# Unused matmuls behind every step, projection pieces in other slots, biases with 128 rows, and the last chunk's masks made by two engines

### Which function is being tuned?

```python
xp = jnp.einsum('bld,de->ble', x, Wx)          # x: (2, 512, 128)
def step(h, xt):
    h_new = jnp.tanh(xt + h @ Wh)
    return (h_new, h_new)
_, hs = jax.lax.scan(step, h0, jnp.swapaxes(xp, 0, 1))
...
router_logits = s @ Wr + br                    # s: the states hs, 8 experts
onehot = jax.nn.one_hot(jnp.argmax(router_logits, axis=-1), 8)
h = jax.nn.gelu(jnp.einsum('bsd,edh->bseh', s, W1) + b1, approximate=False)   # h: 384 wide
y = jnp.einsum('bseh,ehd->bsed', h, W2) + b2
out = x + jnp.einsum('bsed,bse->bsd', y, onehot)
```

### Which lines change?

A function `keep_busy` issues matmuls whose results nobody reads. They stand behind every slot's work, with 208 to 560 columns by the kind of slot, and go to unused columns of the masks' bank, or of the other projection bank in slots 2 to 4; 2048 and 768 columns stand in the tail. The four projection pieces move from slots 3 to 6 to slots 1, 4, 5 and 6. The bias matmuls and the transposed one-hot get 128 rows, the added ones zero. For the last chunk ScalarE makes `mask_one`, `onehotT` and `mask_up`, VectorE makes `hm_hi` straight from the masks in PSUM, and `gm_hi` comes before `g_lo`. Some waits of VectorE and TensorE ahead of chunk 1 move to the places that need them.

```diff
@@ -48,13 +50,26 @@
 S_STORE = 2
 
 
+
 QUARTERS = 4
-S_XP, S_XC = 3, 7
+S_XP, S_XC = (1, S_HM, S_HM + 1, S_HM + 2), 7
 S_XP0, S_XC0 = C - 5, C - 1
 S_IDENT = 2
 PIECE = 256
 PIECES = E * H // PIECE
 LOADS = 3
+
+
+def fill_behind(c, s):
+
+    if c == 0:
+        return 560 if s < S_XP0 else 400
+    if s == 0:
+        return 480
+    return 208 if s == S_HM else 256
+
+
+FILL_ROUTING, FILL_MASKING = 2048, 768
 S_W1 = 4
 S_W2 = S_W1 + PIECES
 S_B = S_W2 + PIECES
...
-        b_sb = sb("b_sb", [64, H + D])
+        b_sb = sb("b_sb", [128, H + D])
...
-        b_part = sb("b_part", [64, H + D], F16)
+        b_part = sb("b_part", [128, H + D], F16)
...
-        onehot = sb("onehot", [128, 2, 32], BF16)
-        onehotT = sb("onehotT", [64, N], BF16)
+        onehot = sb("onehot", [128, 4, 32], BF16)
+        onehotT = sb("onehotT", [128, N], BF16)
...
         stored = [sem(f"stored_{q}") for q in range(2)]
 
...
             own = (s - S_W1) % PIECES
             return slice(own * PIECE, (own + 1) * PIECE)
 
-        def mask_of(half):
-            return (mask[:, 0:HALF * N], z[:, 0, 0:HALF * N])[half].rearrange("p (e n) -> p e n", n=N)
+        def mask_of(c, half):
+            second = z[:, 0, 0:HALF * N] if c < LAST else early_flat
+            return (mask[:, 0:HALF * N], second)[half].rearrange("p (e n) -> p e n", n=N)
 
         def load_part(i, parts):
             return slice(i * E * H // parts, (i + 1) * E * H // parts)
...
                 act.wait_ge(xp_made, 1 + QUARTERS * c)
                 nc.scalar.mul(xp16[:, q, :], pre[:, q, 0:N], 1 / PRE).then_inc(xp16_ready, 1)
 
+            def last_masks():
+
+                act.wait_ge(mask_made, 2 * LAST + 2)
+                nc.scalar.mul(mask_one[:, HALF:E, :], mask_of(LAST, 1), 1.0).then_inc(mask_one_ready, 1)
+                act.wait_ge(hm_ready, 3 * LAST + 1)
+                nc.scalar.mul(mask_one[:, 0:HALF, :], mask_of(LAST, 0), 1.0).then_inc(mask_one_ready, 1)
+                act.wait_ge(onehotT_made, LAST + 1)
+                nc.scalar.mul(onehotT[:, :], z[:, 1, 128:128 + N], UP).then_inc(onehotT_ready, 1)
+                act.wait_ge(mask_one_ready, 2 * LAST + 2)
+                nc.scalar.mul(mask_up[:, :, :], mask_one[:, :, :], UP).then_inc(mask_up_ready, 2)
+
             def ffn_slot(c, s):
-                for half in range(2):
+                if c == LAST and s == S_MASK + 1:
+                    last_masks()
+                for half in range(2 if c < LAST else 0):
                     if s == S_MASK + 1 + half:
                         experts = slice(half * HALF, (half + 1) * HALF)
                         act.wait_ge(mask_made, 2 * c + half + 1)
-                        nc.scalar.mul(mask_up[:, experts, :], mask_of(half), UP).then_inc(mask_up_ready, 1)
+                        nc.scalar.mul(mask_up[:, experts, :], mask_of(c, half), UP).then_inc(mask_up_ready, 1)
                 for k in range(KB):
                     if s == S_GELU[k]:
                         act.wait_ge(z_made, KB * c + k + 1)
-                        nc.scalar.activation(g_hi[:, k, :], z[:, k % 2, 0:N], ACT.Gelu, scale=1 / FFN_SCALE)
+                        nc.scalar.activation(g_hi[:, k, :], z[:, k % 2, 0:N], ACT.Gelu, scale=1 / FFN_SCALE)\
+                          .then_inc(g_hi_ready, 1)
                         nc.scalar.activation(g[:, k, :], z[:, k % 2, 0:N], ACT.Gelu, scale=1 / FFN_SCALE)\
                           .then_inc(g_ready, 1)
 
...
             def ffn_slot(c, q, s):
                 chunk_hi = hi[:, q:q + 1, :, :].rearrange("p o b s -> p o (b s)")
                 chunk_lo = lo[:, q:q + 1, :, :].rearrange("p o b s -> p o (b s)")
+                if c == 0 and s == 0:
+                    dve.wait_ge(br_ready, 1)
                 if s == 0:
                     dve.wait_ge(logits_made, c + 1)
                     nc.vector.tensor_tensor_reduce(out=logit[:, :], in0=z[0:N, 1, 64:64 + E], in1=br_up[:, :],
@@ -361,7 +396,16 @@
                     nc.vector.tensor_scalar(onehot[0:N, 0:2, 0:E],
                                             cand[:, :].rearrange("p (o e) -> p o e", o=1).to_broadcast([N, 2, E]),
                                             first[:, 0:1], None, ALU.is_equal).then_inc(onehot_ready, 1)
-                for half in range(2):
+                if c == LAST and s == S_HM:
+                    for half in range(2):
+                        experts = slice(half * HALF, (half + 1) * HALF)
+                        dve.wait_ge(mask_made, 2 * c + 1 + half)
+                        if half:
+                            dve.wait_ge(mask_one_ready, 2 * c + 1)
+                        nc.vector.scalar_tensor_tensor(hm_hi[:, experts, :], mask_of(c, half), UP,
+                                                       chunk_hi.to_broadcast([D, HALF, N]), ALU.mult, ALU.mult)\
+                          .then_inc(hm_ready, 1)
+                for half in range(2 if c < LAST else 0):
                     if s == S_HM + half:
                         experts = slice(half * HALF, (half + 1) * HALF)
                         dve.wait_ge(mask_up_ready, 2 * c + half + 1)
...
                     dve.wait_ge(mask_one_ready, 2 * c + 2)
                     nc.vector.tensor_tensor(hm_lo[:, :, :], mask_one[:, :, :], chunk_lo.to_broadcast([D, E, N]),
                                             ALU.mult).then_inc(hm_ready, 1)
-                elif s == S_HM + 3:
+                elif s == S_HM + 3 and c < LAST:
                     dve.wait_ge(onehotT_made, c + 1)
-                    nc.vector.tensor_scalar(onehotT[:, :], z[0:64, 1, 128:128 + N], UP, None, ALU.mult)\
+                    nc.vector.tensor_scalar(onehotT[:, :], z[:, 1, 128:128 + N], UP, None, ALU.mult)\
                       .then_inc(onehotT_ready, 1)
                 for k in range(KB):
-                    if s == S_GELU[k]:
+
+                    if s == S_GELU[k] + (c == LAST):
                         dve.wait_ge(g_ready, KB * c + k + 1)
                         low_part(g_lo[:, k, :], g[:, k, :], g_hi[:, k, :], 1 + k).then_inc(g_lo_ready, 1)
-                    elif s == S_GELU[k] + 1:
+                    elif s == S_GELU[k] + (c < LAST):
+                        if c == LAST:
+                            if k == 0:
+                                dve.wait_ge(mask_up_ready, 2 * c + 2)
+                            dve.wait_ge(g_hi_ready, KB * c + k + 1)
                         nc.vector.tensor_tensor(gm_hi[:, k, :, :], mask_up[:, :, :],
                                                 g_hi[:, k:k + 1, :].to_broadcast([128, E, N]), ALU.mult)\
                           .then_inc(gm_ready, 1)
...
                           .then_inc(gm_ready, 1)
 
             def add_residual(c, q):
+                if c == 1:
+                    dve.wait_ge(x_loaded, 16)
                 dve.wait_ge(y_made, c + 1)
                 dve.wait_ge(stored[q], 8 * (c - q))
                 nc.vector.scalar_tensor_tensor(y_sb[:, q, :], y[:, 0:N], 1 / FFN_SCALE, x_of(c), ALU.mult, ALU.add)\
...
                     dve.wait_ge(wr_cast, 1)
                     rest(Wr_pair[:, 1, :], Wr_sb, PRE, Wr_pair[:, 0, :]).then_inc(wr_split, 1)
                     nc.vector.tensor_scalar(br_up[:, :], br_sb, PRE, None, ALU.mult).then_inc(br_ready, 1)
-            dve.wait_ge(x_loaded, 16)
-            dve.wait_ge(br_ready, 1)
             for c in range(1, NCH):
                 q = c % 2
                 for s in range(C):
...
                     return nc.tensor.matmul(columns(pre, q, s), weights, state_part, start=False, stop=True,
                                             skip_group_check=True)
 
-                if s == 0:
+                if s == 0 or t == 1:
                     pe.wait_ge(xp16_ready, t // C + 1)
                 if t > 1:
                     pe.wait_ge(e_ready, t - 1)
-                else:
-                    pe.wait_ge(xp16_ready, 1)
-                    pe.wait_ge(h_ready, 1)
                 nc.tensor.matmul(early[:, 0, :], ident_up[:, :], columns(xp16, q, s), start=True, stop=False)
-                pe.wait_ge(h_ready, t)
+
+                if t > 1:
+                    pe.wait_ge(h_ready, t)
                 rounded = head[:, :] if t > 1 else columns(hi, 0, 0)
                 nc.tensor.matmul(early[:, 0, :], Wh_pair[:, 0, :], rounded, start=False, stop=True)\
                   .then_inc(early_made, 1)
...
                     add_state(Wh_pair[:, i, :], columns(hi, *before(q, s)))
                 pe.wait_ge(lo_ready, t)
                 add_state(Wh_low[:, :], columns(lo, *before(q, s))).then_inc(summed, 1)
+
+            def keep_busy(bank, left, start=True):
+                stream = Wh_pair[:, :, :].rearrange("p i d -> p (i d)")
+                while left > 0:
+                    n = min(left, 2 * D)
+                    nc.tensor.matmul(bank[:, 2 * N:2 * N + n], Wh_low[:, :], stream[:, 0:n], start=start, stop=True,
```

(39 more changed lines are left out.)

### What does the profiler show before the change?

One profiled execution on the slowest core, in us unless ns is written; L12 is line 12 of the kernel. 1 busy time (PEld: TensorE's weight loads), 2 busy tenths in 40 slices (PEclk: granted clock), 3 DMA queues, 4 the chain that ended last, 5 costly groups with the idle time before them and its releaser, 6 DMA issues.

```text
span 349.6 us, 13839 instructions
## 1 busy us (share of the span) xinstructions
PE 333.0 (95%) x5239; PEld 284.4 (81%) x5239; DVE 170.4 (49%) x1442; ACT 214.7 (61%) x1711; POOL 1.1 (0%) x15
## 2 busy tenths in 40 slices
PE   4789999999999999999999999999999999999987
PEld 3568888888888888888888888888888888887866
DVE  2774545354454445445354454444445353554544
ACT  5986566565666656566565666656666665666641
POOL 1000000000000000000000000000000000000000
PEclk9999999999999999999999999999999999999999
DMA  7500000000000000000000000000000000000000
GB/s 255 200 0 3 3 6 3 2 8 3 6 3 7 2 2 8 2 6 4 6 4 3 7 2 7 3 2 7 2 7 3 6 3 5 6 4 6 2 6 6
DMA packets 4321, 5.34 MB, mean 15 GB/s; under 512 B 2656, under 2 KB 2912, under 8 KB 4256
## 3 DMA queue, kind: packets, MB, share of 16 engines
q1 hardware_dynamic: 4112, 4.40, 3.9%
q10 hardware_dynamic: 144, 0.07, 0.1%
HBM read 3.94 MB, written 0.52 MB: 13 GB/s over the span
## 4 chain that ended last, share of the span: by engine, by line
PE 88%; ACT 7%; DVE 3%; issue 1%; DMA 1%
PE z L502 20%; PE y L512 19%; PE early L473 17%; PE pre L460 15%; PE pre L455 5%; PE early L470 4%; PE z L485 2%; ACT hi L257 2%; PE mask L529 2%; ACT state L251 1%; DVE onehot L361 1%; ACT W_pair L287 1%; ACT W_pair L291 1%; PE z L529 1%; PE z L520 1%
## 5 line engine op out<-in xcount | busy, mean ns | idle before, releaser
L257 ACT ACTIVATE hi<-early 128x2 f16<-128x2 f32 x511 | 91.3, 179 | 122.7 <-PE early L473 119.4
L330 DVE CUSTOM_DVE_ANT_0 lo<-state,hi 128x2 f16<-128x2 f32 x512 | 85.7, 167 | 162.6 <-ACT state L251 131.8
L470 PE MATMUL early<-xp,ident_up 128*128 128x2 f16 x511 | 97.2, 190 | 7.2 <-ACT xp L267 0.6
L460 PE MATMUL pre<-hi,Wh_pair 128*128 128x2 f16 x1022 | 98.9, 167 | 0.0
L460 PE MATMUL pre<-lo,Wh_low 128*128 128x2 f16 x511 | 94.0, 184 | 0.0
L473 PE MATMUL early<-head,Wh_pair 128*128 128x2 f16 x510 | 92.5, 181 | 0.3
L253 ACT ACTIVATE head<-pre 128x2 f16<-128x2 f32 x511 | 86.8, 170 | 0.0
L251 ACT ACTIVATE state<-pre 128x2 f32<-128x2 f32 x512 | 80.9, 158 | 0.7 <-PE pre L545 0.7
L473 PEld LDWEIGHTS early<-head,Wh_pair 128*128 128x128 f16 x510 | 54.8, 108 | 28.4 <-ACT head L253 0.2
L460 PEld LDWEIGHTS pre<-hi,Wh_pair 128*128 128x128 f16 x1022 | 71.4, 109 | 0.0
L512 PE MATMUL y<-gm_hi,W_pair 128*128 128x64 f16 x768 | 70.0, 233 | 0.0
(11 more groups left out here) (68 smaller groups left out, 241.0 us busy)
## 6 DMA issues: line engine op xcount, KB each, us to landing
W_sb<-in_W_dram SPq DMA_DIRECT2D x3, 512.0 KB, 6.4
W_sb<-in_W_dram SPq DMA_DIRECT2D x6, 256.0 KB, 7.3
out_dram<-y_sb SPq DMA_DIRECT2D x16, 32.0 KB, 1.5
x_sb<-in_xT_dram SPq DMA_DIRECT2D x1, 480.0 KB, 8.1
b_sb<-in_bias_dram SPq DMA_DIRECT2D x1, 128.0 KB, 7.9
head_x_sb<-in_head_x_dram SPq DMA_DIRECT2D x1, 96.0 KB, 2.1
head_h_sb<-in_head_h_dram ACTq DMA_DIRECT2D x1, 65.0 KB, 2.3
small_sb<-in_small_dram SPq DMA_DIRECT2D x1, 8.0 KB, 7.5
```

The source lines that it names most:

```text
L257: nc.scalar.activation(columns(hi, q, s), early[:, 0, :], ACT.Tanh, scale=1 / PRE).then_inc(e_ready, 1)
L330: return nc.vector.tensor_tensor_reduce(out=out, in0=v, in1=v_hi, scale=UP, scalar=0.0, op0=ALU.subtract, op1=ALU.max, accum_out=extreme[: ...
L460: return nc.tensor.matmul(columns(pre, q, s), weights, state_part, start=False, stop=True, skip_group_check=True)
L470: nc.tensor.matmul(early[:, 0, :], ident_up[:, :], columns(xp16, q, s), start=True, stop=False)
```

### What were the times without the change?

| | |
|---|---|
| median of 3 runs | 352.0 us (351.5 to 352.22) |
| the profiled execution: its own time | 351.76 us |
| its span | 349.6 us |
| PE busy | 333.0 us, 95% |
| PEld (weight loads) busy | 284.4 us, 81% |
| ACT busy | 214.7 us, 61% |
| DVE busy | 170.4 us, 49% |
| granted clock | 1.000 |
| chain of waits | PE 88%, ACT 7%, DVE 3% |

### Did it help?

New time over old: 1.0028, so close to no change.

| | before | changed |
|---|---|---|
| median of 20 runs each | 352.21 us (351.48 to 352.83) | 353.06 us (351.17 to 354.53) |
| ratio, 95% interval | | 1.0028 (1.0017 to 1.0039) |
| the profiled execution: its own time, its span | 351.76 us, 349.6 us | 354.17 us, 352.0 us |
| first state to last state (the loop) | 333.50 us | 337.17 us |
| last state to the last `y_sb` (the tail) | 9.56 us | 7.62 us |

The kernel became slower by 0.3%. The two parts moved in opposite directions: the loop took 3.7 us more and the tail 1.9 us less. The profiled execution of the changed kernel lies 1.1 us above its median.

What follows compares the result with a forecast made beforehand. The prediction took the kernel to be bound by a chain of latencies run once per time step, not by any engine's work. Its terms, 2.5 + 2.5 + 1.5 + 2.5 = 9 us, gave 352 - 9 = 343 us, range 333 to 350.

Steps and rivals of the forecast that it cites:

- 256 to 560 added columns per slot lift the clock: In the loop, unused columns behind each slot's work should lift the array from 1.2 to 2.4 GHz; 2.5 us in all.
- The price of an overrun: Full slots at 1.2 GHz: passes plus 256 columns overrun 0.51 us by 0.06 or more, 22 us; about 365 us, slower 0.09.
- The chain, not TensorE's work, sets the step: Per time step in the loop, about 0.65 us of latencies; six passes and unused matmuls stay off it while they fit.
- The gain from the clock: On the loop's chain of 2-column matmuls, the faster clock gives a guessed 0.005 us a step, 2.5 us in all.
- the array runs at 1.2 GHz in the loop before: Loop loads about 0.05 us apart mean the lower level, though the granted clock reads 1.00 throughout.
- The projection piece out of slot 3: Slot 3 takes 0.82 us, 0.17 more than a plain one; moving the piece frees about 2.5 us.
- The biases with 128 rows: Bias matmuls with 64 rows change TensorE's tile shape; 128 rows save 0.1 us a chunk, 1.5 us.
- The tail: Behind the loop, passes at the faster level and masks taken straight from PSUM by both engines save about 2.5 us.

### Why was the prediction wrong?

The forecast was 343 us, with 333 to 350; the kernel takes 353.06 us, slower than before. The main cause is that TensorE's clock does not stay up. It falls to 1.2 GHz once in every chunk but chunk 1, which it enters at that level, and there the unused matmuls no longer fit into the time that TensorE has to spare behind a step. In the profiled executions the loop loses 7.3 us to them against a kernel without them (337.17 against 329.89 us) and the tail gets back 1.9 us; by medians, without the unused matmuls the kernel takes 348.53 us, 4.5 us less.

**The step that failed: that 256 to 560 added columns per slot lift the clock, taken as if they also held it.** The forecast treated the level as one for the whole loop: either up, or down, with 365 us and a chance of 0.09 for slower. In fact 150 of 479 steps of chunks 1 to 15 ran at 1.2 GHz, 133 of them in slots 2 to 12. From chunk 2 on the clock fell in slots 0 to 6, where no expert passes stand and TensorE has, beside the 208 to 480 added columns, only the masks and the projection pieces; it rose again in slots 11 to 16, under the passes. More columns change this: with 448 to 640 in slots 0 to 6 and 384 behind the passes the clock fell once in the profiled execution, and the kernel took 348.18 us. That points to the sparse slots, but does not single them out, since the columns behind the passes grew too; and the one fall came in slot 2 of chunk 1, with the same columns with which the level held in the same slots of all later chunks. What exactly makes the clock fall stays open. The Trainium skill, "TensorE: Matmul & The Clock Gate", section "What's actually happening", says that the low level is the default and that activity releases it. These traces agree with it: in the changed kernel the level rose under the passes and was lost in the sparse slots, each time round from chunk 2 on.

Over the 20 executions of the changed kernel a lower mean granted clock goes with a longer time (correlation -0.76): the fastest (351.17 us) had 0.853 and the slowest (354.53 us) 0.830. So a part of its spread, 3.4 us against 1.4 before, is probably the clock's.

**The price of an overrun.** I gave 0.06 us to each full slot at 1.2 GHz. It is 0.022 us there (0.667 against 0.645). The 0.36 us taken for the six passes held the whole record of the last load, 0.10 us; six loads 0.053 us apart are 0.32, and with 0.21 for 256 columns 0.53, which is 0.02 over the 0.51 us that were free. The large price was one that I had not counted: a projection piece holds TensorE for some 0.3 us, and in slots 4 to 6 with it and 208 or 256 columns a step takes 0.78 to 0.83 us at 1.2 GHz in the mean of each slot, 0.14 to 0.17 more than in the kernel without unused matmuls. In chunk 0, with 400 columns beside a piece, it was 0.27 more (0.91 against 0.64). The sum over chunks 1 to 15: 150 steps at 1.2 GHz with 0.063 us more each are 9.4 us, 308 steps at 2.4 GHz with 0.010 less are 3.0 us, a net 6.4; chunk 0, with its four steps of 0.91 us, adds 0.9.

**The chain, not TensorE's work, sets the step as long as that work fits.** Right: the plain step is 0.644 us with and without six passes, and at 2.4 GHz it stays at 0.635 us whether 256 or 384 unused columns follow the passes. The gain from the clock was taken as 0.005 us a step, a guess; it is 0.010. It is the clock's and not the columns': with unused matmuls only behind slots 7 to 31, slots 0 and 1 have none, run at 2.4 GHz and take 0.634 us. Were the clock up in all 512 steps, that would be 5.1 us, the most that the unused matmuls can give in the loop. In fact no kernel with them had a faster loop than the one without (329.89 us): it took 337.17 us in the changed kernel, 330.29 with more columns and 330.13 with them only behind slots 7 to 31. The nearest to a gain was the one with more columns once its clock stayed up: 20.53 us a chunk against 20.64, 1.5 us over 14 chunks, while its one fall cost 2.3.

**That the array runs at 1.2 GHz in the loop before, against a granted clock of 1.00.** Right, and the 53 ns between loads of 64-column passes was the evidence. The trace of before has its first record of the clock at 344.1 us, a rise, and the profile reads 1.00 wherever no record precedes; the page of the kernel without unused matmuls has no row of the clock at all, with the same spacing. The Trainium skill, "TensorE: Matmul & The Clock Gate", section "Wait — 56ns, not 53.3ns?", gives start to start as the columns over 1.2 GHz when cold and over 2.4 GHz plus about 2.5 ns when warm; for 64 columns that is, by estimate, 53 and 29 ns. The tail of the kernel before agrees: 0.88 us for 16 loads, less 0.10 for the last, over 15 distances is 52 ns each; 0.52 less 0.10 gives 28 ns.

**The other terms, which held nearly.** The projection piece out of slot 3: 2.5 us forecast, 15 x (0.803 - 0.659) = 2.2 us measured with the unused matmuls away. The biases with 128 rows: 1.5 us forecast; slots 11, 15 and 19, which carry a bias in the loop, fell from 0.660, 0.680 and 0.680 to 0.645 each without the unused matmuls, 0.085 us a chunk or 1.3 us. The loads around a bias show it, first before and then without the unused matmuls, with 128 rows:

```profile
118.63 0.12 PEld L502 LDWEIGHTS z<-hm_lo,W_pair 128*128 128x128 f16 x1
118.81 0.10 PEld L485 LDWEIGHTS z<-onehotT,b_part 64*128 64x128 f16 x1
118.98 0.24 PEld L502 LDWEIGHTS z<-hm_hi,W_pair 128*128 128x128 f16 x4
...
117.43 0.12 PEld L562 LDWEIGHTS z<-hm_lo,W_pair 128*128 128x128 f16 x1
117.47 0.10 PEld L544 LDWEIGHTS z<-onehotT,b_part 128*128 128x128 f16 x1
117.50 0.29 PEld L562 LDWEIGHTS z<-hm_hi,W_pair 128*128 128x128 f16 x4
```

With 64 rows the load comes 0.18 us after the one ahead of it and the next 0.17 after it; with 128 rows 0.04 and 0.03. The tail: 2.5 us forecast, 1.9 measured, where faster passes and new masks were given as the reasons. With the masks made by both engines and no unused matmuls the tail took 9.53 us against 9.56; with them 7.62, and its 16 loads took 0.54 us from the start. In the kernel without them the clock, by the spacing of its loads, rose later in the tail: its last 16 loads at the lower level began 2.4 us before the last load (341.22 against 343.66), and in the kernel before the clock rose 3.0 us ahead of it (344.1 against 347.07), so that more of this tail ran at 1.2 GHz. What the masks gave is seen ahead of the rise. The third stretch of 16 loads, which begins with the clock still down, first before and then without the unused matmuls:

```profile
343.84 0.61 PEld L502 LDWEIGHTS z<-hm_hi,W_pair 128*128 128x128 f16 x16
...
339.89 0.93 PEld L562 LDWEIGHTS z<-hm_hi,W_pair 128*128 128x128 f16 x16
```

It began 6.09 us after the last state (337.75) before, and 5.50 us after it (334.39) without them: the masks and the biases with 128 rows together gave 0.6 us up to there, and the later rise took it back. Whether the 2048 and 768 unused columns of the tail are needed was not tested: where they stood, the clock was already up at the last state.

### What carries over to other kernels?

Here unused matmuls to lift the clock paid in the dense stretch behind the loop (7.62 us against 9.53), and in none of three forms in the loop, which a chain of latencies binds. In such a loop they must fit at the lower level too, or stand only in slots that have room at 1.2 GHz: between a fall and the next rise they run at exactly the speed that they were to cure. Read first what the faster clock can give on the chain (here 0.010 us of 0.645) and compare it with what an overrun costs (0.14 to 0.17 us beside a projection piece, 0.27 with 400 columns). And read the level from the spacing of weight loads, since a profile without a record of the clock reads 1.00.

### What did the runs show of the hardware?

- The clock changed between its two levels about 30 times in one execution of the changed kernel. It fell in chunk 0 too, at 21.8 us, after slots that held 560 unused columns each in about 0.64 us. In two kernels whose slots 1 to 15 of chunk 0 were the same it first rose at 14.9 us (the changed kernel) and at 9.5 us (with more columns from slot 16 on).
- At 1.2 GHz 128 more columns in a full slot cost 0.106 us a step, at 2.4 GHz nothing.
- The chain of matmuls with 2 columns hardly gains from the upper level: 0.635 against 0.645 us a step, although the array runs twice as fast (loads of 64-column passes 28 against 52 ns apart).
- A bias matmul with 64 rows among matmuls with 128 cost its slot 0.015 to 0.035 us, and the loads before and behind it stood 0.17 to 0.18 us apart; with 128 rows its slots took 0.645 us, as the others.
